# A normalise, gate and convolve kernel: low parts and bias splits moved between engines

### Which function is being tuned?

```python
v = group_norm(x, groups=32)                                     # eps 1e-5
yc = relu(einsum('bnhw,mn->bmhw', v, w_c1) + b_c1)               # 64 hidden channels
c = einsum('bmhw,nm->bnhw', yc, w_c2) + b_c2                     # a gate term per channel
yd = relu(conv3x3(v, w_d1) + b_d1)                               # 64 hidden channels
d = einsum('bmhw,km->bkhw', yd, w_d2) + b_d2                     # a gate term per tap (9)
attn = 1.0 + tanh(d[:, None] + c[:, :, None])                    # channel x tap x pixel
out = einsum('bnkhw,onk->bohw', patches3x3(v) * attn, W)         # 9 gated taps
return x + out
```

### Which lines change?

ACT now writes the tap biases twice from PSUM, once as float32 (`dsb`) and once as bfloat16 (`dhi`), so DVE's first cast goes, and the split has three DVE parts (gates 12 to 14 of a pair) where it had four (12 to 15). The low part of `yc`, a DVE instruction in gate 14, becomes a GpSimd piece in gate 14. GpSimd's pieces are started at other gates, so that they come to one for each of an image's 72 gates, and its root of the variance is called from inside that row of pieces. The statistics of the next image leave gates 0 and 1 of the second pair for gates 2 and 5.

```diff
@@ -59,22 +59,23 @@
 DRAIN_AT = 2
 NORMALISE_AT, NORMALISE_LAST_AT = 2, 9
 
-STATS = {0: 1, 1: 1, 2: 3, 3: 1, 4: 1, 6: 1, 7: 1, 8: 1, 9: 6}
+STATS = {2: 4, 3: 1, 4: 1, 5: 1, 6: 1, 7: 1, 8: 1, 9: 6}
 CHAN_AT, DEV_AT, EPS_AT, ROOT_AT = 10, 16, 1, 2
 X_HIGH_AT, X_LOW_AT = 3, 9
-ROWS_HIGH_AT = (6, 9, 9, 15)
+ROWS_HIGH_AT = ((6, 9, 9, 15), (6, 9, 12, 17), (7, 11, 11, 16), (6, 10, 10, 15))
 WINDOWS = (0, 3, 1, 2)
 M12_AT, HIDDEN_D_AT, TAP_BIAS_AT, HIDDEN_C_AT = 9, 11, 12, 12
-YD_REST_AT, YC_REST_AT = 11, 14
-SPLIT_TAPS_AT = (12, 13, 14, 15)
+YD_REST_AT = 11
+
+YC_REST_AT = 14
+SPLIT_TAPS_AT = (12, 13, 14)
 CONV_AT = 5
 ROW_SUMS_AT, TAP_PRODUCTS_AT, CHANNEL_AT = 7, 9, 9
 MEAN_AT, VAR_AT = 12, 16
-ROWS_AT = 3
-ROWS_STATS_AT, X_LOW_AFTER = 0, 5
-ROWS_HIGH_STATS_AT = (6, 9, 10, 15)
+ROWS_AT = (3, 2, 5, 4)
+X_LOW_AFTER = 5
 XT_SLOTS = 3
 
 
@@ -287,6 +288,8 @@
 
         U0, HI0, LO0, USED0, DR0, ST0 = 2, 2, 2, 4, 4, 16
 
+        ROOT_GATE = 2 * STEPS + ROOT_AT
+
         LAST_IN_YP = 2 * PAIRS * B - 2
 
         def sum_of(n):
@@ -369,6 +372,10 @@
             w = WINDOWS[c]
             return eng.tensor_tensor(flat(xtl[:, q % 2, w])[:, part], xt[:, c % XT_SLOTS, part],
                                      flat(xth[:, q % 2, w])[:, part], ALU.subtract)
+
+        def yc_rest(eng, p):
+
+            eng.tensor_tensor(yc[:, 0, 1], hidden(p, 1), yc[:, 0, 0], ALU.subtract).then_inc(yc_low, 1)
 
         WHOLE = slice(0, FLAT)
         PARTS = (slice(0, FLAT // 2), slice(FLAT // 2, FLAT))
@@ -440,18 +447,25 @@
                 if half == 1:
                     ins.then_inc(xcl_done, 1)
 
-            def split_rows(p, q, g, x_low_of=None):
+            def split_rows(p, q, g, x_low_of=None, root_of=None):
 
 
                 pool.wait_ge(xn_done, p + 1)
                 steps = [0]
 
                 def at_gate():
+                    if (g + steps[0]) % STEPS == YC_REST_AT:
+                        pool.wait_ge(yc_high, p)
+                        pool.wait_ge(lo_done, g + steps[0] - 1 + LO0)
+                        yc_rest(nc.gpsimd, p - 1)
+                        steps[0] += 1
                     if x_low_of is not None and steps[0] == X_LOW_AFTER:
                         for quarter in range(4):
                             pool.wait_ge(lo_done, g + steps[0] - 1 + LO0)
                             x_low_quarter(x_low_of, x_low_of % PAIRS, quarter // 2, quarter % 2)
                             steps[0] += 1
+                    if root_of is not None and g + steps[0] == IMG * (root_of - 1) + ROOT_GATE:
+                        root(root_of)
                     pool.wait_ge(lo_done, g + steps[0] - 1 + LO0)
                     steps[0] += 1
 
@@ -478,6 +492,8 @@
                     window(c + XT_SLOTS)
                 for c in range(WIN - XT_SLOTS, WIN):
                     low_part(c)
+                if root_of is not None and g + steps[0] <= IMG * (root_of - 1) + ROOT_GATE:
+                    root(root_of)
 
             root(0)
             pool.wait_ge(wd_scaled, 3)
@@ -512,19 +528,21 @@
             def ahead(i, q):
 
                 g = IMG * i + STEPS * q
+                at = g + ROWS_AT[q]
                 if q == 1 and i < B - 1:
-                    split_rows(PAIRS * i + q + 2, (q + 2) % PAIRS, g + ROWS_STATS_AT, PAIRS * i + q + 1)
+                    split_rows(PAIRS * i + q + 2, (q + 2) % PAIRS, at, PAIRS * i + q + 1, i + 1)
                 else:
-                    split_rows(PAIRS * i + q + 2, (q + 2) % PAIRS, g + ROWS_AT)
+                    split_rows(PAIRS * i + q + 2, (q + 2) % PAIRS, at)
 
             for i in range(B - 1):
                 ahead(i, 0)
                 ahead(i, 1)
-                root(i + 1)
                 ahead(i, 2)
                 ahead(i, 3)
             ahead(B - 1, 0)
             ahead(B - 1, 1)
+            pool.wait_ge(yc_high, PAIRS * B)
+            yc_rest(nc.gpsimd, PAIRS * B - 1)
 
 
         @block.scalar
@@ -584,7 +602,9 @@
 
             def tap_bias(p):
                 act.wait_ge(d_done, p + 1)
-                nc.scalar.activation(dsb[:], yp[:, 0, :], ACT.Identity, bias=vec[:, 4:5]).then_inc(dsb_done, 1)
+                for out in (dsb[:], dhi[:, 0]):
+                    ins = nc.scalar.activation(out, yp[:, 0, :], ACT.Identity, bias=vec[:, 4:5])
+                ins.then_inc(dsb_done, 1)
 
 
             act.wait_ge(norm_loaded, 3 * 16)
@@ -631,7 +651,7 @@
                     rows_high(1, 1, 2 if e == 1 else 3)
                 if not (last and q >= PAIRS - 2):
                     for c in range(WIN):
-                        if e == (ROWS_HIGH_STATS_AT if q == 1 and not last else ROWS_HIGH_AT)[c]:
+                        if e == ROWS_HIGH_AT[q][c]:
                             rows_high(p + 2, (q + 2) % PAIRS, c)
                 if not (last and q == PAIRS - 1):
                     if e == X_HIGH_AT:
@@ -677,7 +697,7 @@
                     ins = nc.vector.tensor_reduce(wpart[:, c:c + 1], stage, AX.X, ALU.max,
                                                   apply_absolute_value=True)
                     if c == 0:
-                        for part in range(4):
+                        for part in range(3):
                             split_taps(0, 0, part)
                 link(ins)
                 link(nc.vector.tensor_tensor(wmax[:, n:n + 1], wpart[:, 0:1], wpart[:, 1:2], ALU.max))
@@ -801,24 +821,17 @@
                 dve.wait_ge(yd_high, p + 1)
                 nc.vector.tensor_tensor(yd[:, 1], hidden(p, 0), yd[:, 0], ALU.subtract).then_inc(yd_low, 1)
 
-            def yc_rest(p):
-                dve.wait_ge(yc_high, p + 1)
-                nc.vector.tensor_tensor(yc[:, 0, 1], hidden(p, 1), yc[:, 0, 0], ALU.subtract).then_inc(yc_low, 1)
-
             def split_taps(p, q, part):
 
                 if part == 0:
                     dve.wait_ge(dsb_done, p + 1)
-                    nc.vector.tensor_copy(dhi[:, 0], dsb[:]).then_inc(dstep, 1)
-                if part == 1:
-                    dve.wait_ge(dstep, 3 * p + 1)
                     nc.vector.scalar_tensor_tensor(out=dsb[:], in0=dhi[:, 0], scalar=vec[:, 6:7], in1=dsb[:],
                                                    op0=ALU.mult, op1=ALU.add).then_inc(dstep, 1)
+                if part == 1:
+                    dve.wait_ge(dstep, 2 * p + 1)
+                    nc.vector.tensor_copy(dhi[:, 1], dsb[:]).then_inc(dstep, 1)
                 if part == 2:
-                    dve.wait_ge(dstep, 3 * p + 2)
-                    nc.vector.tensor_copy(dhi[:, 1], dsb[:]).then_inc(dstep, 1)
-                if part == 3:
-                    dve.wait_ge(dstep, 3 * p + 3)
+                    dve.wait_ge(dstep, 2 * p + 2)
                     nc.vector.scalar_tensor_tensor(out=dpart[:, q % 2], in0=dhi[:, 1], scalar=vec[:, 7:8], in1=dsb[:],
                                                    op0=ALU.mult, op1=ALU.add).then_inc(dpart_done, 1)
 
@@ -907,7 +920,8 @@
             x_low(0, 0, 1)
             m12_rest(0)
             yd_rest(0)
-            yc_rest(0)
+            dve.wait_ge(yc_high, 1)
+            yc_rest(nc.vector, 0)
             weight_max(4)
             weight_diagonal(diag_w, 4).then_inc(wmax_done, 1)
             dve.wait_ge(norm_loaded, 3 * 16)
@@ -958,8 +972,6 @@
                 if q == 0 and e == NORMALISE_LAST_AT:
                     normalise(i, p + 3, 3)
                 if not (last and q == PAIRS - 1):
-                    if e == YC_REST_AT:
-                        yc_rest(p + 1)
                     if e in SPLIT_TAPS_AT:
                         split_taps(p + 1, q + 1, SPLIT_TAPS_AT.index(e))
                 if q == 1 and e in STATS and not last:
```

### What does the profiler show before the change?

The page is one execution under the profiler, slowest core; times in us unless marked ns, Lnnn a source line. Parts: engine busy times, 40 slices in busy tenths (PEclk is TensorE's granted clock), DMA queues, the critical chain, the costliest instruction groups (busy, mean ns, idle before and its releaser), DMA issues.

```text
span 2104.1 us, 44720 instructions
## 1 busy us (share of the span) xinstructions
PE 2049.2 (97%) x18212; PEld 874.5 (42%) x18212; DVE 1863.6 (89%) x1918; ACT 1588.2 (75%) x2130; POOL 735.4 (35%) x551
## 2 busy tenths in 40 slices
PE   3799999999999999999999999999999999999999
PEld 1344444444444444444444444444444444444444
DVE  7999888998899888998889988899888998888887
ACT  3777878777777778777777777877777777777776
POOL 4543333433333333433334333343333334333200
PEclk9899999999999999999999999999999999999999
DMA  4131012110031110311112111130111301111101
GB/s 156 30 121 32 20 46 110 57 46 26 26 125 42 47 46 7 125 41 46 46 46 86 46 41 46 46 108 25 45 43 46 126 12 40 41 46 46 46 6 61
DMA packets 33035, 115.82 MB, mean 55 GB/s; under 512 B 3008, under 2 KB 3648, under 8 KB 32576
## 3 DMA queue, kind: packets, MB, share of 16 engines
q1 hardware_dynamic: 32400, 112.83, 15.3%
q10 hardware_dynamic: 432, 0.14, 0.0%
HBM read 71.01 MB, written 33.55 MB: 50 GB/s over the span
## 4 chain that ended last, share of the span: by engine, by line
PE 81%; DVE 14%; issue 2%; ACT 2%; POOL 0%; DMA 0%; SPq 0%; DVEq 0%; ACTq 0%; POOLq 0%
PE acc L1050 56%; PE yp L1069 12%; PE sc L1003 5%; DVE u L834 5%; DVE ul L842 4%; PE yp L1090 2%; PE sc L999 2%; ACT t L550 2%; DVE dhi L819 2%; PE yp L1050 1%; PE yp L1101 1%; DVE dsb L815 0%; PE yp L1080 0%; DVE bnst L733 0%; PE acc L1022 0%
## 5 line engine op out<-in xcount | busy, mean ns | idle before, releaser
L550 ACT ACTIVATE t<-sc,vec 128x512 f32<-128x512 f32 x1152 | 713.9, 659 | 446.3 <-PE sc L1003 280.7
L834 DVE SCALAR_TENSOR_TENSOR u<-t,xn 128x1024 f32<-128x1024 f32 x576 | 703.1, 1221 | 203.2 <-ACT t L550 202.2
L1050 PE MATMUL acc<-uh,wh 64*128 64x512 f16 (+1 forms) x4504 | 861.1, 377 | 0.2 <-DVE osb L854 0.2
L1050 PE MATMUL acc<-uh,wl 64*128 64x512 f16 (+1 forms) x4504 | 855.0, 374 | 0.0
L1050 PE MATMUL acc<-ul,wh 64*128 64x512 f16 (+1 forms) x4504 | 855.0, 374 | 0.0
L842 DVE TENSOR_TENSOR ul<-u,uh 128x1024 f16<-128x1024 f32 x576 | 713.8, 1239 | 7.8 <-ACT uh L557 7.8
L557 ACT ACTIVATE uh<-u 128x1024 f16<-128x1024 f32 x576 | 609.4, 1058 | 0.4 <-DVE u L834 0.4
L365 POOL TENSOR_TENSOR xt<-xn 128x528 f32<-128x528 f32 (+1 forms) x244 | 329.6, 1351 | 676.2 <-DVE ul L842 481.7
L370 POOL TENSOR_TENSOR xtl<-xt,xth 128x528 f16<-128x528 f32 (+1 forms) x244 | 353.2, 1447 | 493.6 <-DVE ul L842 478.2
L1050 PEld LDWEIGHTS acc<-uh,wh 64*128 64x128 f16 x4504 | 222.7, 94 | 383.8 <-PE acc L1050 143.1
L1050 PEld LDWEIGHTS acc<-uh,wl 64*128 64x128 f16 x4504 | 224.0, 94 | 257.8 <-issue 0.6
(11 more groups left out here) (124 smaller groups left out, 975.7 us busy)
## 6 DMA issues: line engine op xcount, KB each, us to landing
xraw<-in_x_dram SPq DMA_DIRECT2D x32, 1024.0 KB, 8.8
osb<-in_x_dram SPq DMA_DIRECT2D x32, 1024.0 KB, 5.0
out_dram<-osb SPq DMA_DIRECT2D x31, 1024.0 KB, 4.0
yc<-yc SPq DMA_DIRECT2D x64, 128.0 KB, 2.3
wstage<-in_w_out_dram SPq DMA_DIRECT2D x1, 1280.0 KB, 14.9
osb<-in_w_out_dram SPq DMA_DIRECT2D x1, 1024.0 KB, 16.9
out_dram<-osb SPq DMA_DIRECT2D x2, 512.0 KB, 2.8
uh<-in_w_d_dram SPq DMA_DIRECT2D x1, 576.0 KB, 3.9
```

Source lines behind the costliest of these rows:

```text
L550: nc.scalar.activation(t[:, :, h, :], sc[:, h, :].rearrange("p (r c) -> p r c", c=COLS), ACT.Tanh, bias=vec[:, 2 + h:3 + h]).then_inc(t_do ...
L834: nc.vector.scalar_tensor_tensor(out=u[:, l % 2].rearrange("p (r c) -> p r c", c=COLS), in0=t[:].rearrange("p r h c -> p (r h) c"), scalar ...
L1050: ins = nc.tensor.matmul(sum_of(n)[:, m, :].rearrange("p (r c) -> p r c", c=COLS)[:, rows], w[part, k, h, m * P:(m + 1) * P], v[part, l % ...
```

### How fast was the old version?

| | before |
|---|---|
| median time of 3 runs | 2106.9 us |
| the profiled execution's own time | 2105.9 us |
| its span in the profile | 2104.1 us |
| PE busy | 2049.2 us (97%) |
| DVE busy | 1863.6 us (89%) |
| ACT busy | 1588.2 us (75%) |
| POOL busy | 735.4 us (35%) |
| chain that ended last | PE 81%, DVE 14%, issue 2%, ACT 2% |

### Faster or slower?

Change in run time: -0.36%.

| | before | after |
|---|---|---|
| median time | 2106.9 us (7 runs) | 2099.2 us (7 runs, 2098.3 to 2100.0) |
| ratio to before | | 0.9964, 95% interval 0.9952 to 0.9975 |
| the profiled execution's span | 2104.1 us | 2097.1 us |
| PE busy | 2049.2 us | 2044.8 us |
| DVE busy | 1863.6 us | 1807.4 us |

The account below looks back on a forecast made before the run. PE was taken to bound the kernel; stops 9.3 us, second pairs 1.4 us, statistics perhaps 1 us and start 0.4 us made 12 us at most, taken as 10 us: 2097 us, range 2092 to 2104 us.

Parts of the forecast that it names:

- PE bounds the kernel and only its short stops can be won: Whole kernel: PE, busy 97% of the span with matmuls unchanged, leaves only its short stops to be won.
- 31 stops of 0.30 us: Gates 12 to 15 of nearly every pair: PE's scores wait through tanh for DVE; removing this gives 9.3 us.
- seven second pairs 0.2 us more: Second pair of each image: the same stop, estimated at 0.5 us, gives 0.2 us more each, 1.4 us.
- statistics 1 us: Next image's statistics, moved to other gates: perhaps 1 us won.
- start 0.4 us: Kernel's start: one cast leaves the chain, 0.4 us won.
- DVE loses a cast of 0.42 us, the low part of 0.69 us and 1.00 us of the second cast's meeting with a piece: Gates 12 to 15: DVE is relieved of 2.1 us a pair, far more than it is late, so PE's stop goes.
- ACT's extra write of the biases falls where ACT waits for PE: On ACT: the added write, about 0.65 us, lands in time ACT spends waiting for PE.
- Some stops may survive, so 10 us: Discount on the sum: stops may survive in part, so 10 us is taken instead of 12 us at most.
- The other side: GpSimd pieces at every gate meet DVE's casts and low parts: PE loses 15.5 us, giving 2112 us; slower had chance 0.07.

### Why was the prediction about right in the time, and off in two terms?

The main cause of the measured 7.6 us: in the kernel before, a GpSimd piece ran beside DVE's second bias cast in gate 14 of nearly every pair, the cast took 1.35 us in the mean instead of 0.42 us, and that gate, which also held `yc`'s low part, was too long for PE's lead. The change takes the cast out of the piece's way. Two runs show that the meeting itself costs the time. Leaving one GpSimd gate free in the kernel before, with no work moved between engines, made the cast 0.42 us and the time 2091.8 us, 14.3 us less than the kernel before took beside it (2106.1 us). And with `yc`'s low part back on DVE in the changed kernel, moving one piece of each pair by one gate, away from `dpart`, took the time from 2124.0 to 2103.9 us. The change as made won 13.8 us of matmul distances behind the first 120 us and gave 6.8 us back, through ACT.

- *PE bounds the kernel and only its short stops can be won.* Held: the two fastest runs, by different edits, took 2091.9 us (the changed kernel with ACT's copies spread out) and 2091.8 us (the kernel before with one GpSimd gate left free). Neither has a listed wait of PE behind the first 120 us, and no distance between two matmuls there differs between them by more than 0.045 us.
- *31 stops of 0.30 us, seven second pairs 0.2 us more, statistics 1 us, start 0.4 us: 12 us at most.* Nearly all stops went, and the sum was low: 13.8 us behind the first 120 us, against 11.7 us forecast without the start, and 0.5 us at the start. Not counted was a stop of 0.11 us at the first scores of two pairs an image, 1.9 us in all. The statistics' 1 us is not borne out as a term of its own: the 0.22 us stop in the second pair's first gates went, but it also went with the statistics left in place and one GpSimd gate free.
- *DVE loses a cast of 0.42 us, the low part of 0.69 us and 1.00 us of the second cast's meeting with a piece, 2.1 us a pair, so the stop goes.* The end was right, the weights not. Of the three the 1.00 us, the contention, was enough. With the biases' first cast given back to DVE the kernel was about 2 us faster than the change (2097.1 us). With `yc`'s low part given back it took 2124.0 us, but 2103.9 us when the piece that then met `dpart` was left out of that gate. So `yc`'s move mattered mostly by what it kept from colliding.
- *ACT's extra write of the biases falls where ACT waits for PE.* This step failed in the third pair. ACT had no idle time there, since the change also puts two row-sum copies of 1.0 us each into gate 11, and in the fourth pair two into gate 10. The prediction costed the write and not the moved copies. The copies made a stop of 0.55 us in each fourth pair, and together with the second write one of 0.39 us in each third pair; moving one copy in each of those pairs back to gate 9 took both away, and the kernel took 2091.9 us.
- *Some stops may survive, so 10 us.* The discount was about the right size for the wrong reason, and that the forecast came this near is in part luck: of the old stops only 0.09 us in each third pair survived, and new ones on ACT's side took 6.8 us. The net was 7.6 us, and 2099.2 us lay inside 2092 to 2104 us.
- *The other side: GpSimd meets DVE where DVE has no slack.* It didn't happen in the change, but it is real: with `yc`'s low part on DVE and a piece beside `dpart`, the kernel was 17.5 us slower than the kernel before beside it (2106.5 us).

How long a piece and a DVE instruction hold each other up where DVE has slack is another matter: with one GpSimd gate left free in the kernel before, three pieces in a row still stretched two `ul` from 1.22 to 2.15 and 1.86 us in the second pair, and PE did not stop.

### What carries over to other kernels?

Before moving work off a busy engine, look in its timeline for an instruction that takes two or three times as long as its like: here one piece of another engine kept out of one gate was worth 14.3 us, as much as the whole change once its own new stops were taken out (2091.8 and 2091.9 us), and more than the change as made. What stopped PE here was the load of a single gate and not the sum over gates 12 to 15: with `yc`'s low part back on DVE that sum was 3.5 us a pair against 3.9 us in the kernel before, and the stops were larger. And each copy that is moved to fit a new order must be costed in the step where it lands, on its own engine.

### What did the runs show of the hardware?

Some DVE instructions that start behind a GpSimd piece take about as long as the rest of the piece and their own time together, as if they mostly waited for the piece's end. In the kernel before the cast ended at 1014.53 us, 0.29 us after the piece; with `yc`'s low part back on DVE, `dpart` ended 0.54 us after its piece (1023.15 against 1022.61 us). Spans on POOL are rough. In turn, pieces that start inside a DVE instruction with two SBUF inputs are long: 1.48 us inside `yc`'s low part in the kernel before and 1.69 us in the run with it back on DVE, beside 1.18 to 1.32 us for `xt` and `xtl` pieces that started while DVE was idle. Timelines of DVE and POOL in the kernel with one gate free, second pair:

```profile
1144.66 2.15 DVE L844 TENSOR_TENSOR ul<-u,uh 128x1024 f16<-128x1024 f32 x1
```

```profile
1144.43 4.81 POOL L365 TENSOR_TENSOR xt<-xn 128x528 f32<-128x528 f32 x3
```

Not every DVE instruction is held up: `u`, which reads `t` from PSUM and one operand from SBUF, has a mean of 1221 to 1223 ns in all these runs, though pieces run beside it. The Trainium skill's page "GPSIMD Engine Reference", section "Specifications", says that GpSimd's SBUF interfaces are shared with VectorE, with contention for DVE instructions in a 2-port mode or with two SBUF inputs. The traces agree for two SBUF inputs: `dpart` and `ul`, which have them, were stretched (0.75 to 1.67 us, 1.22 to 2.15 us), and `u`, which has one, was not. The cast has one SBUF input too and was stretched (0.42 to 1.35 us); in which mode it ran no trace here shows.
